# The first weight tile and the last output unit of a two-layer cross-attention, each in two halves

## What was changed

The first weight tile is loaded, rounded and subtracted in two halves of 512 columns, with semaphores of their own for the first half, and TensorE takes the first four of its eight column groups when the first half is there. The context tiles 1 to 3 are loaded each behind one weight tile more than before. VectorE's tables, which stood ahead of its first subtraction, are cut in two: `table_rows` (3 steps) now stands behind the fourth tile, `table_sums` (7 steps) behind the sixth. SyncE's wait for 17 steps stays where it was. The last output unit is computed as two halves of 256 columns in two banks, each added and stored by itself.

```diff
+        C_AT = [0, 2, 3, 4]
...
-                sp.dma_start(stage[n % NST], src).then_inc(w_in[n % NST], 16)
-
-            for i in range(4):
-
+                if n == 0:
+                    sp.dma_start(stage[0][:, 0:512], src[:, 0:512]).then_inc(w0_in, 16)
+                    sp.dma_start(stage[0][:, 512:1024], src[:, 512:1024]).then_inc(w_in[0], 16)
+                else:
+                    sp.dma_start(stage[n % NST], src).then_inc(w_in[n % NST], 16)
...
-                w_load(i)
+            c_load(0)
+            w_load(0)
+            w_load(1)
+            c_load(1)
+            w_load(2)
+            c_load(2)
+            w_load(3)
+            c_load(3)
...
-            store_y(LAST - 1)
+            t, col = 3, (TOTAL - 1) % NCH * Q
+            for half in range(2):
+                sp.wait_ge(res_done, LAST + half)
+                sp.dma_start(yT[t * P:(t + 1) * P, col + 256 * half:col + 256 * half + 256],
+                             res_tile(LAST - 1)[:, 256 * half:256 * half + 256]).then_inc(y_out[t], 16)
...
+            def project_last():
+                u = LAST - 1
+                t = u % 4
+                pe.wait_ge(o_done, LAST)
+                pe.wait_ge(oun_done, 2 * LAST)
+                for half, bank in enumerate((out_bank(u), pv_ps[0])):
+                    cols = slice(256 * half, 256 * half + 256)
+                    for kk in range(4):
+                        for n, (wt, oo) in enumerate(((wo_hi, o_hi), (wo_lo, o_hi), (wo_hi, o_lo))):
+                            mm = pe.matmul(bank[:, 0:256], wt[:, 1, t, kk, :], oo[:, 4 + kk, cols],
+                                           start=(kk == 0 and n == 0), stop=(kk == 3 and n == 2))
+                    mm.then_inc((half_done, out_done)[half], 1)
...
-                pe.wait_ge(w_lo_done, AT[w] + 1)
+                if w:
+                    pe.wait_ge(w_lo_done, AT[w] + 1)
+                else:
+                    pe.wait_ge(w0_lo_done, 1)
...
+                        if w == 0 and m == 4:
+                            pe.wait_ge(w_lo_done, 1)
...
-            tables()
...
-                if n < 4:
-                    dve.wait_ge(c_hi_done, n + 1)
-                    ks = slice(2 * n, 2 * n + 2)
+                if n in C_AT:
+                    i = C_AT.index(n)
+                    dve.wait_ge(c_hi_done, i + 1)
+                    ks = slice(2 * i, 2 * i + 2)
...
+                if n == 0:
+                    dve.wait_ge(w0_hi_done, 1)
+                    nc.vector.tensor_tensor(s_lo[0][:, 0:512], stage[0][:, 0:512], s_hi[0][:, 0:512], ALU.subtract)\
+                      .then_inc(w0_lo_done, 1)
...
+                if n == 3:
+                    table_rows()
+                if n == 5:
+                    table_sums()
...
+                if u == LAST - 1:
+                    dve.wait_ge(res_done, u - 3)
+                    for half, (bank, done) in enumerate(((out_bank(u), half_done), (pv_ps[0], out_done))):
+                        part = res_tile(u)[:, 256 * half:256 * half + 256]
+                        dve.wait_ge(done, 1 if half == 0 else u + 1)
+                        nc.vector.tensor_tensor(part, bank[:, 0:256], part, ALU.add).then_inc(res_done, 1)
+                    return
```

More of the change, by code:

```diff
@@ L146, in two_cross_attentions @@
         w_in = [sem(f"w_in{i}") for i in range(NST)]
+        w0_in = sem("w0_in")
+        w0_hi_done = sem("w0_hi_done")
+        w0_lo_done = sem("w0_lo_done")
         w_hi_done = sem("w_hi_done")
@@ L206, in two_cross_attentions @@
         out_done = sem("out_done")
+        half_done = sem("half_done")
         res_done = sem("res_done")
@@ L302, in w_load, with c_load @@
                 src = Wq0[w * P:(w + 1) * P, :] if l is None else (Wk0 if w < KTL else Wv0)[kk * P:(kk + 1) * P, :]
-                sp.dma_start(stage[n % NST], src).then_inc(w_in[n % NST], 16)
-            for i in range(4):
+                if n == 0:
[3 more added lines that the diff above has]
+                    sp.dma_start(stage[n % NST], src).then_inc(w_in[n % NST], 16)
+            def c_load(i):
                 ks = slice(2 * i, 2 * i + 2)
@@ L527, in _ @@
                     load_res(TOTAL - 1, s - 4)
-            store_y(LAST - 1)
+            t, col = 3, (TOTAL - 1) % NCH * Q
[3 more added lines that the diff above has]
+                             res_tile(LAST - 1)[:, 256 * half:256 * half + 256]).then_inc(y_out[t], 16)
             for t in range(XT):
-                sp.wait_ge(y_out[t], 16 * TOTAL)
+                sp.wait_ge(y_out[t], 16 * (TOTAL + (1 if t == 3 else 0)))
         @block.tensor
@@ L707, in _ @@
                     before_out(u)
+                if u == LAST - 1:
+                    project_last()
+                elif u >= 0:
                     project_out(u, (0, 1))
@@ L712, in _ @@
                     project_group(k, range(4, 8))
-                if u >= 0:
+                if 0 <= u < LAST - 1:
                     project_out(u, (2, 3))
@@ L750, in _ @@
                 sl = n % NST
-                if n < 4:
-                    act.wait_ge(c_in[n], 16)
-                    nc.scalar.copy(c_hi[:, 2 * n:2 * n + 2, :], c_f[:, 2 * n:2 * n + 2, :]).then_inc(c_hi_done, 1)
+                if n in C_AT:
+                    i = C_AT.index(n)
+                    act.wait_ge(c_in[i], 16)
+                    nc.scalar.copy(c_hi[:, 2 * i:2 * i + 2, :], c_f[:, 2 * i:2 * i + 2, :]).then_inc(c_hi_done, 1)
+                if n == 0:
+                    act.wait_ge(w0_in, 16)
+                    nc.scalar.copy(s_hi[0][:, 0:512], stage[0][:, 0:512]).then_inc(w0_hi_done, 1)
                 act.wait_ge(w_in[sl], 16 * (n // NST + 1))
-                if l is not None:
+                if n == 0:
+                    nc.scalar.copy(s_hi[0][:, 512:1024], stage[0][:, 512:1024]).then_inc(w_hi_done, 1)
+                elif l is not None:
                     need(act, w_used, w - 3)
@@ L902, in is_row, with table_rows @@
                                                     op0=ALU.is_lt, op1=ALU.mult))
-            def tables():
+            def table_rows():
                 dve.wait_ge(pool_c, 2)
@@ L909, in tables, with table_sums @@
                 link(nc.vector.tensor_scalar(ident[:, :], tok[:, 0:P], row_s[:, 0:1], None, ALU.is_equal))
+            def table_sums():
                 link(nc.vector.tensor_tensor(comb[:, :], ident[:, 0:32], ident[:, 32:64], ALU.add))
@@ L960, in full_max @@
                 nc.vector.transpose(mrow[:, buf, :].bitcast(F32), m_all.bitcast(F32)).then_inc(mrow_done, 1)
-            tables()
             for n, (l, w) in enumerate(TILES):
                 sl = n % NST
-                if n < 4:
-                    dve.wait_ge(c_hi_done, n + 1)
-                    ks = slice(2 * n, 2 * n + 2)
+                if n in C_AT:
+                    i = C_AT.index(n)
+                    dve.wait_ge(c_hi_done, i + 1)
+                    ks = slice(2 * i, 2 * i + 2)
                     nc.vector.tensor_tensor(c_lo[:, ks, :], c_f[:, ks, :], c_hi[:, ks, :], ALU.subtract).then_inc(c_lo_done, 1)
+                if n == 0:
+                    dve.wait_ge(w0_hi_done, 1)
+                    nc.vector.tensor_tensor(s_lo[0][:, 0:512], stage[0][:, 0:512], s_hi[0][:, 0:512], ALU.subtract)\
+                      .then_inc(w0_lo_done, 1)
                 dve.wait_ge(w_hi_done, n + 1)
-                if l is not None:
+                if n == 0:
+                    nc.vector.tensor_tensor(s_lo[0][:, 512:1024], stage[0][:, 512:1024], s_hi[0][:, 512:1024], ALU.subtract)\
+                      .then_inc(w_lo_done, 1)
+                elif l is not None:
                     nc.vector.tensor_tensor(s_lo[w % 4], stage[sl], s_hi[w % 4], ALU.subtract).then_inc(w_lo_done, 1)
```

## The program it belongs to

```python
q = hidden_states @ Wq
k = encoder_hidden_states @ Wk
v = encoder_hidden_states @ Wv
...
logits = jnp.einsum('bhqd,bhkd->bhqk', q, k) * scale
...
col_bias = col_bias.at[:, token_indices_A].set((-SUPPRESS * suppress_A_in)[:, None])
col_bias = col_bias.at[:, token_indices_B].set((-SUPPRESS * suppress_B_in)[:, None])
logits = logits + col_bias[None, None, :, :]
probs = jax.nn.softmax(logits, axis=-1)
out = jnp.einsum('bhqk,bhkd->bhqd', probs, v)
out = out.transpose(0, 2, 1, 3).reshape(B, HW, HEADS * HEAD_DIM)
out = out @ Wo + bo
out = out + residual
```

## Where the time went without the edit

| what | value |
|---|---|
| time, median of 3 executions | 1078.66 us (1076.71 to 1080.08) |
| profiled execution: time / span of the trace | 1073.48 us / 1071.7 us |
| TensorE matmuls (PE) busy | 1041.7 us, 97% of the span |
| VectorE (DVE) busy | 902.2 us, 84% |
| ScalarE (ACT) busy | 863.0 us, 81% |
| GpSimd (POOL) busy | 735.9 us, 69% |
| chain that ended last, by engine | PE 89%, DMA 4%, DVE 2%, issue 2%, SyncE's queue (SPq) 1%, ACT 1% |

### One profiled run, no edit

How to read it: one execution, slowest core, us unless ns; L and a number is a source line. 1 busy time by engine, 2 the same in 40 slices (tenths; PEclk the granted TensorE clock), 3 DMA queues, 4 the chain that set the end, 5 groups by cost and what they waited for, 6 DMA issues and landing times.

```text
span 1071.7 us, 17561 instructions
## 1 busy us (share of the span) xinstructions
PE 1041.7 (97%) x4832; PEld 861.9 (80%) x4832; DVE 902.2 (84%) x1297; ACT 863.0 (81%) x1674; POOL 735.9 (69%) x579
## 2 busy tenths in 40 slices
PE   6999989999999999999999999999999999999988
PEld 6889977788888888887777777888888788888867
DVE  8777879988888888889998899888888888888874
ACT  5567879888888888888888888888888888888871
POOL 2013459687787778686777758787787778687683
PEclk9999999999999999999999999999999999999999
DMA  7966655363646644364647745363546545353542
GB/s 277 343 205 193 210 151 173 98 180 81 173 121 181 162 124 141 109 172 111 192 132 191 188 138 153 83 185 83 166 126 179 159 121 143 107 166 82 148 125 100
DMA packets 101648, 165.37 MB, mean 154 GB/s; under 512 B 34192, under 2 KB 40496, under 8 KB 100400
## 3 DMA queue, kind: packets, MB, share of 16 engines
q1 hardware_dynamic: 101216, 164.22, 53.3%
q10 hardware_dynamic: 336, 0.02, 0.0%
HBM read 103.83 MB, written 26.28 MB: 121 GB/s over the span
## 4 chain that ended last, share of the span: by engine, by line
PE 89%; DMA 4%; DVE 2%; issue 2%; SPq 1%; ACT 1%; POOL 0%; DVEq 0%; ACTq 0%
PE bank L553 32%; PE bank L618 31%; PE bank L602 9%; PE lg_pair L576 5%; PE lg_pair L589 5%; PE bank L659 2%; PE bank L656 2%; DMA qa<-qa 2%; PE lg_pair L618 2%; DMA o_f<-Wk 1%; PE lg_pair L682 1%; PE bank L682 1%; DVE res L1056 1%; DMA o_f<-Wv 1%; DVE res L1061 1%
## 5 line engine op out<-in xcount | busy, mean ns | idle before, releaser
L1141 POOL TENSOR_TENSOR p_lo<-probs,p_hi 128x512 fp32r<-128x512 f32 x256 | 326.0, 1294 | 213.0 <-ACT p_hi L826 212.3
L735 ACT CAST qa<-bank 64x512 fp32r<-64x512 f32 x256 | 148.9, 582 | 102.7 <-PE bank L553 96.9
L1121 POOL TENSOR_TENSOR o_f<-o_f,bc 128x512 f32<-128x512 f32 x128 | 166.9, 1304 | 87.4 <-DMA bc<-rows_d 87.2
L951 DVE TRANSPOSE_TENSOR_REDUCE mred<-lg_pair 128x32 f32<-128x1024 f32 x128 | 159.6, 1247 | 70.8 <-PE lg_pair L576 70.7
L618 PE MATMUL bank<-o_hi,wo_hi 128*128 128x512 f32 x488 | 195.0, 400 | 7.2 <-DVE res L1061 3.1
L618 PE MATMUL bank<-o_lo,wo_hi 128*128 128x512 f32 x488 | 190.4, 390 | 0.0
L618 PE MATMUL bank<-o_hi,wo_lo 128*128 128x512 f32 x488 | 190.2, 390 | 0.0
L1048 DVE TENSOR_TENSOR o_f<-bank,o_f 64x512 f32<-64x512 f32 x256 | 173.8, 679 | 16.8 <-ACT o_f L833 1.3
L944 DVE TENSOR_TENSOR qb<-bank,qa 64x512 fp32r<-64x512 f32 x256 | 171.3, 669 | 8.3 <-ACT qa L735 4.3
L1128 POOL TENSOR_TENSOR o_lo<-o_f,o_hi 128x512 fp32r<-128x512 f32 x124 | 163.8, 1321 | 6.5 <-DMA v_d<-o_lo 3.4
L833 ACT COPY o_f<-bank 64x512 f32<-64x512 f32 x256 | 149.2, 583 | 9.5 <-POOL o_lo L1128 3.3
(11 more groups left out here) (150 smaller groups left out, 1634.4 us busy)
## 6 DMA issues: line engine op xcount, KB each, us to landing
bc<-rows_d SPq DMA_DIRECT2D x128, 256.0 KB
qa<-qa SPq DMA_DIRECT2D x128, 128.0 KB, 2.8
qb<-qa SPq DMA_DIRECT2D x128, 128.0 KB, 2.7
x_f<-x_d SPq DMA_DIRECT2D x36, 256.0 KB, 4.3
x_f<-xT SPq DMA_DIRECT2D x32, 256.0 KB, 4.3
res<-xT SPq DMA_DIRECT2D x32, 256.0 KB, 4.6
x_d<-res SPq DMA_DIRECT2D x32, 256.0 KB, 4.5
res<-x_d SPq DMA_DIRECT2D x28, 256.0 KB, 4.5
```

The source lines that it names most:

```text
L735: nc.scalar.copy(qa[0:D, buf, h, :], q_bank(k)[h * D:(h + 1) * D, :]).then_inc(qhi_done, 1)
L951: nc.vector.tensor_reduce(mred[:, buf, :], lg_pair[buf][:, :].rearrange("p (b q) -> p b q", q=32), AX_X, ALU.max, apply_transpose=True).th ...
L1121: nc.gpsimd.tensor_tensor(o_f[:, k % OBUF, :], o_f[:, k % OBUF, :], bc[:, k % BBUF, :], ALU.mult).then_inc(on_done, 1)
L1141: nc.gpsimd.tensor_tensor(p_lo[:, h, :], probs[:, h, :], p_hi[:, h, :], ALU.subtract).then_inc(plo_done, 1)
```

## Forecast, written ahead of the run

The prediction took TensorE, busy for 97% of the span, to bound the kernel, with the first value tile's load deciding at the head. Its sum was 1078.66 + 2.6 (later load) - 0.5 (tail) = 1080.8 us, range 1076.8 to 1084.3 us.

## Timing with the edit

Run time stayed within half a per cent, up by 0.21%.

The changed kernel takes 1078.93 us (median of 22 executions, 1075.1 to 1081.51), the kernel before 1076.49 us (22 executions, 1072.88 to 1080.56) beside it. The ratio is 1.0021, with a 95% interval of 1.0012 to 1.0031: slower by 0.2%, or 2.3 us (1.3 to 3.3 us). The 1078.66 us that the forecast started from was the median of only three executions; the 22 of both kernels that are compared here stand beside each other.

The account below looks back on a forecast made before the run.

Parts of the forecast that it names:

- TensorE's start at the first tile comes about 2 us earlier and doesn't count: Head, first tile: start about 2 us earlier than 8.45 us; TensorE would only wait longer for the first value tile.
- The forecast's other way: Head: if SyncE's wait isn't what releases the load, the head's 2 us count and the time is 1076.2 us.
- The step count makes SyncE's stores 2.6 us later: Head, SyncE's 17-step wait: second table half behind the sixth tile's low part; 1.2 us plus 1.45 us, about 2.6 us later.
- The value tiles start later by about as much as the stores, since the transfers are back to back: First value tile: landing and the matmul start at 34.39 us move by about as much as the wait, +2.6 us.
- the strong way to a clearly slower time: Head: TensorE, idle some 5 us, restarts at lower clock, 2 us more, transfers bunch: 1084 us; slower by over 0.3%: 0.23.
- the likeliest case: Whole run: the sum, 1080.8 us, slower by 0.2%; chance of within 0.3% 0.70.
- The tail gives 0.5 us back: Tail: addition about 0.35 us less, store perhaps 0.3 us less, 24 narrow matmuls perhaps 0.15 us more: -0.5 us.

## Looking back

### Why the prediction was right, and which steps of it were mis-sized

The changed kernel took 1078.93 us against 1076.49 us of the kernel before: slower by 0.2%, as forecast (+2.1 us forecast, +2.3 us measured). The main cause of the slower time is SyncE's wait for 17 table steps ahead of the four suppression stores. The change left the count at 17 but put seven of the steps, the second half of VectorE's tables, behind the sixth weight tile's low part, and so last. So the stores, and with them the loads of all later weight tiles, waited for steps that the stores don't need. With that count lowered from 17 to 10 in the changed kernel, and nothing else touched, the ratio to the kernel before fell from 1.0021 (1.0012 to 1.0031) to 0.9983 (0.9967 to 0.9999). That is shown by the run. What the parts are worth is read from two traces each of before and changed. Below, the value tiles are the weight tiles of Wv, and the first logits are TensorE's first logits matmul, with which the main loop's work begins; it needs a copy of Q's rows that a DMA makes:

| stage, us from the start | before | changed | means differ by |
|---|---|---|---|
| suppression stores issued | 18.54, 18.86 | 21.96, 21.71 | +3.1 |
| load of the first value tile issued, by the chain | 25.51, 24.94 | 27.13, 27.00 | +1.8 |
| first matmul of the value tiles | 34.39, 34.69 | 37.15, 37.11 | +2.6 |
| end of the first four value tiles | 45.60, 45.86 | 49.93, 49.85 | +4.2 |
| first logits | 56.90, 58.37 | 60.92, 60.73 | +3.2 |
| start of the last addition to the end | 3.26, 3.28 | 2.64, 2.66 | -0.6 |

With 0.16 us for the narrower last matmuls (1.43 + 1.45 us instead of 2.72) the sum is 3.2 - 0.62 + 0.16 = 2.7 us, inside the measured 1.3 to 3.3 us.

Point by point:

- **TensorE's start at the first tile comes about 2 us earlier and doesn't count: right.** It came 2.6 and 2.1 us earlier (5.87 and 6.38 against 8.45 us), and TensorE's idle time ahead of the value tiles grew from 0.68 and 0.33 us to 3.01 and 3.26 us. When the stores were moved behind all loads of the changed kernel, the value tiles started at 34.33 us, as before the change, behind VectorE's own work: the early start wasn't returned there either. The forecast's other way, that SyncE's wait isn't what releases the value tile's load (1076.2 us, just outside the forecast's own range from 1076.8 us), is ruled out: with the wait lowered to 10 steps the value tiles started 1.8 us earlier than in the changed kernel.
- **The step count makes SyncE's stores 2.6 us later: right, but for a part that was left out.** They came 3.1 us later on average (3.4 and 2.9 us by pairs of traces). The forecast counted one subtraction and the second half of the tables. From the start of the last bias step to the first store it was 0.3 us before and is 2.9 us now: the 2.6 us forecast. What it left out is that the first half of the tables and the last context tile's subtraction now also stand ahead of the bias steps: the last of these started 0.8 and 0.3 us later (19.07 and 18.82 against 18.23 and 18.55 us).
- **The value tiles start later by about as much as the stores, since the transfers are back to back: the size, +2.6 us, is what was measured, for a reason half right.** SyncE caught up 1.3 us between the stores and the value tile's load (+3.1 to +1.8 us): in the two traces of before one load in between took 1.88 and 1.23 us to issue, in those of the changed kernel none took more than 0.43 us; why is open. Still the value tile landed 2.6 us later (34.77 and 34.73 against 32.00 and 32.30 us). The loads ahead of it, from the tenth tile on, had started 3.1 us later, and from 28 us until it landed the DMA engines were busy in all four traces (a share of 0.95 or more). That the landing follows these transfers and not the issue is read from the figures; no run shows it by itself. The page "DMA: Bandwidth & Descriptors" of the Trainium skill, section "Anatomy of one DMA — SWDGE (gpsimd) path", says that a semaphore wait happens on the issuing sequencer, ahead of dispatch, and that the DMA engines only take what is in their queues. The section is about DMAs issued from GpSimd; the trace agrees for SyncE's, with no load issued behind that of 13.30 us until 23.74 us and 0 GB/s from 20 to 22 us (61 and 21 GB/s in the two traces of before).
- **The clock was priced as the strong way to a clearly slower time, at 2 us behind some 5 us of idle time; it belongs in the likeliest case, at 1.5 us.** In both traces of the changed kernel the granted clock fell to 0.50 at the value tiles, behind 3.01 and 3.26 us of idle time, and the first twelve matmuls took 4.60 and 4.56 us instead of 3.06 and 3.02. With ten matmuls put into the idle time they took 2.86 us at full clock. The page "TensorE: Matmul & The Clock Gate" of the Trainium skill, section "HAM oscillation — how this bites in real kernels", describes a restart at the low clock behind waits for DMA; these traces agree.
- **What wasn't in the sum is the wait for the copied Q rows at the first logits.** Before the change TensorE waited there for 0.41 and 1.63 us, after it for nothing. That takes up 1.0 us on average of a start that is 4.2 us later at the end of the four value tiles. So the forecast of 0.2% was met to the digit in part by luck: the two terms that its sum lacks, the clock (+1.6 us up to the end of these tiles) and this wait (-1.0 us), cancel for the most part.
- **The tail gives 0.5 us back: right.** It is -0.62 + 0.16 = -0.46 us by the means of the two pairs of traces: the addition 0.42 instead of 0.69 us, the store behind it 2.2 instead of 2.6 us, the matmuls 2.88 instead of 2.72 us. The times can't show so little; only the traces do.

What stays open: the main loop between the first logits and the last addition took 1011.5 and 1014.1 us in the two traces of before and 1011.7 and 1014.9 us in those of the changed kernel. That spread is as large as the effect and doesn't go with the change. In the second trace of before some 1.7 us of it are the clock: it fell to 0.50 there, with a mean of 0.57 from 1038 to 1042 us. In the second trace of the changed kernel the clock stayed at 1.00 in the main loop, and the cause is open. With the wait lowered to 10 steps, and with the stores moved behind all loads, the changed kernel ran 0.2% faster than the kernel before (0.9983 and 0.9980, intervals just under 1); the tail explains 0.5 us of these 2 us, the rest is open. In the kernel before with the wait raised from 17 to 20 steps the late head showed in the trace (value tiles at 36.55 us, first logits at 60.22 us), but its time, 1.0012 (0.9995 to 1.0029), doesn't exclude no change.

### What to carry to other kernels

When work is moved behind something, look for every wait on a shared counter that the moved work increments: a wait for "the first 17 steps" means other steps after the move, and it can hold up a queue that has nothing to do with them. An earlier start of the bounding engine is worth nothing if its next input isn't earlier too; and longer idle time ahead of that input can cost again, at a lower clock (here 1.5 us). Where the effect is 0.2%, take two traces of each kernel: positions at the head differed by 1.5 us between two executions of the same program.

### What the runs showed of the hardware that had not been expected

- VectorE's first table steps were slow at the old place, beside GpSimd's memsets. In both traces of before the 128x128 conversion took 1.94 us from 1.20 us on, while a memset ran from 1.26 us for 1.80 us, and the 128x128 comparison took 1.63 us beside the next memset; each ended 0.08 us after its memset. At the new place, with GpSimd idle, they took 0.22 and 0.29 us. VectorE's 128x32 addition took 0.19 us beside a memset and without one. The page "SBUF — State Buffer" of the Trainium skill, section "SBUF: two separate sides", says that VectorE in some modes and GpSimd share a pair of ports as an exclusive lock, which goes to whichever starts first; the ends of these rows agree, but the conversion, which by that rule waited, starts 0.06 us ahead of the memset in the trace. No run took the memsets away.
- The granted clock fell to 0.50 behind idle times of TensorE of 3.01 and 3.26 us (changed kernel) and of 2.15 us (the old kernel with the wait for twenty steps); TensorE was busy without a pause from the restart until it was back at 1.00. The length of the idle time alone doesn't decide it. It stayed at 1.00 behind 2.67 us in the changed kernel, and in the second trace of before it fell behind 1.41 us, in a wait that all eight traces have (1.39 to 1.43 us) and that left it at 1.00 in the other seven:

```profile
595.27 0.70 PE L598 MATMUL lg_pair<-qa,ka 128*128 128x512 f32 x2 [2.67 <-DMA ka<-kl_d]
```

```profile
1037.02 0.70 PE L589 MATMUL lg_pair<-qb,kb 128*128 128x512 f32 x2 [1.41 <-issue]
```
